# Expert steps: rows transposed as 32-bit words of two halves, 6 transposes in place of 11, each between two products

## The diff under test

Two neighbouring 16-bit halves are taken as one 32-bit word. Four transposes of 128 by 128 words, with a float32 identity, replace the eight of the gathered rows. For h, the high and the low half of its first 128 columns are written interleaved and turned as words by one transpose; its last 64 columns, high and low, still go by one 16-bit transpose. After a transpose of words the halves of one kind stand in every second column, so the products read their stationary operand with a step of two, and the host lays the gate and up weights out in that order. The transposes are no longer together: three of the gathered rows and two of h stand after the matmuls of the down product, and the fourth of the rows after the first matmul of gate and up.

```diff
-                copy(hs[:, s.slot(2), 0:INTER], hf[:, s.slot(2), :]).then_inc(hhi_done, 1)
+                copy(hs[:, s.slot(2), 0:2 * INTER:2], hf[:, s.slot(2), :]).then_inc(hhi_done, 1)
...
-                V.tensor_tensor(hs[:, s.slot(2), 2 * P:3 * P], hf[:, s.slot(2), 0:P], hs[:, s.slot(2), 0:P], ALU.subtract).then_inc(hlo_done, 1)
+                V.tensor_tensor(hs[:, s.slot(2), 1:2 * P:2], hf[:, s.slot(2), 0:P], hs[:, s.slot(2), 0:2 * P:2], ALU.subtract).then_inc(hlo_done, 1)
...
+            def part_of_x(s, px, k):
+                at = (2 * px + k // 2) * 2 * P
+                return xt[:, s.slot(2), at + k % 2:at + 2 * P:2]
...
-                        last = mm(ps[:, s.slot(2), 0:2 * INTER], xt[:, s.slot(2), at:at + P], w[:, cols], start=(m == 0), stop=(m == 3 * KT - 1))
+                        last = mm(ps[:, s.slot(2), 0:2 * INTER], part_of_x(s, px, k), w[:, cols], start=(m == 0), stop=(m == 3 * KT - 1))
+                        if m == 0:
+                            turn_x(s + 1, 3)
...
-            def transpose_x(s):
...
-                for n in range(8):
-                    last = nc.tensor.transpose(ps[:, 2 + s.slot(2), :].bitcast(F16)[:, n * P:(n + 1) * P], xg[:, s.slot(GROUP), n * P:(n + 1) * P], ident)
...
+            def turn_x(s, n):
...
+                cols = slice(n * P, (n + 1) * P)
+                part = nc.tensor.transpose(ps[:, 2 + s.slot(2), cols], xg_words[:, s.slot(GROUP), cols], ident32[:, :])
...
+            def turn_h(s, n):
...
+                    nc.tensor.transpose(ps[:, 4 + s.slot(2), 0:P], hs_words[:, s.slot(2), :], ident32[:, :])
+                else:
+                    nc.tensor.transpose(ps[:, 4 + s.slot(2), :].bitcast(F16)[:, 2 * P:3 * P], hs[:, s.slot(2), 2 * P:4 * P:2], ident).then_inc(ht_mm, 1)
...
+                high, low, rest = h[:, 0:2 * P:2], h[:, 1:2 * P:2], h[:, 2 * P:3 * P]
...
+                mm(y, high, w_hi[:, bass.ds(d0, T)], start=True, stop=False)
+                if h_too:
+                    turn_h(s + 1, 0)
+                mm(y, high, w_lo[:, bass.ds(d0, T)], start=False, stop=False)
+                if h_too:
+                    turn_h(s + 1, 1)
+                mm(y, low, w_hi[:, bass.ds(d0, T)], start=False, stop=False)
+                if x_too:
+                    turn_x(s + 5, 0)
+                mm(y, rest, w_hi[:, bass.ds(d1, T)], start=False, stop=False)
+                if x_too:
+                    turn_x(s + 5, 1)
+                mm(y, rest, w_lo[:, bass.ds(d1, T)], start=False, stop=True).then_inc(d_mm, 1)
+                if x_too:
+                    turn_x(s + 5, 2)
```

More of the change, by code:

```diff
@@ L212, in xattn_moe @@
         xg = pr[:, :, :].bitcast(F16)
+        xg_words = pr[:, 0:GROUP, :]
         xt = o_raw[:, 0, :, :].bitcast(F16)
@@ L216, in xattn_moe @@
         hf = rope_b[:, :, 0:INTER]
-        hs = rope_s[:, :, :].bitcast(F16)[:, :, 0:2 * INTER]
-        ht = x2[:, :, :].bitcast(F16)[:, :, 0:3 * P].rearrange("p r (b t) -> p r b t", b=3)
+        hs = rope_s[:, :, :].bitcast(F16)[:, :, 0:4 * P]
+        hs_words = rope_s[:, :, 0:P]
+        ht = x2[:, :, :].bitcast(F16)[:, :, 0:3 * P]
         ps = ctxs.enter_context(nc.psum_tensor("ps", [P, 8, T], F32))
@@ L982, in read_ht @@
                 need(act, d_mm, s.count(1, 0) if not isinstance(s.k, int) or s.count(1) > 1 else 0)
-                copy(ht[:, s.slot(2), :, :], ps[:, 4 + s.slot(2), :].bitcast(F16)[:, 0:3 * P].rearrange("p (b t) -> p b t", b=3)).then_inc(ht_out, 1)
+                copy(ht[:, s.slot(2), :], ps[:, 4 + s.slot(2), :].bitcast(F16)[:, 0:3 * P]).then_inc(ht_out, 1)
             def read_xt(s):
@@ L1479, in low_of_h @@
                 dve.wait_ge(hhi_done, s.count(1, 1))
-                V.tensor_tensor(hs[:, s.slot(2), 2 * P:3 * P], hf[:, s.slot(2), 0:P], hs[:, s.slot(2), 0:P], ALU.subtract).then_inc(hlo_done, 1)
-                V.tensor_tensor(hs[:, s.slot(2), INTER:2 * P], hf[:, s.slot(2), P:INTER], hs[:, s.slot(2), P:INTER], ALU.subtract).then_inc(hlo_done, 1)
+                V.tensor_tensor(hs[:, s.slot(2), 1:2 * P:2], hf[:, s.slot(2), 0:P], hs[:, s.slot(2), 0:2 * P:2], ALU.subtract).then_inc(hlo_done, 1)
+                V.tensor_tensor(hs[:, s.slot(2), 2 * INTER:4 * P:2], hf[:, s.slot(2), P:INTER], hs[:, s.slot(2), 2 * P:2 * INTER:2], ALU.subtract).then_inc(hlo_done, 1)
             splits, places = {}, {}
@@ L1871, in gate_up @@
                     for px, w in ((HI, w_hi), (HI, w_lo), (LO, w_hi)):
-                        at = (px * KT + k) * P
-                        last = mm(ps[:, s.slot(2), 0:2 * INTER], xt[:, s.slot(2), at:at + P], w[:, cols], start=(m == 0), stop=(m == 3 * KT - 1))
+                        last = mm(ps[:, s.slot(2), 0:2 * INTER], part_of_x(s, px, k), w[:, cols], start=(m == 0), stop=(m == 3 * KT - 1))
+                        if m == 0:
+                            turn_x(s + 1, 3)
                         m += 1
@@ L1875, in gate_up @@
                 last.then_inc(gu_mm, 1)
-            def transpose_x(s):
-                pe.wait_ge(gathered[s.slot(GROUP)], s.rounds(GROUP, 16, 16))
-                need(pe, xt_out, s.count(1, -1))
-                for n in range(8):
-                    last = nc.tensor.transpose(ps[:, 2 + s.slot(2), :].bitcast(F16)[:, n * P:(n + 1) * P], xg[:, s.slot(GROUP), n * P:(n + 1) * P], ident)
[L1882 to L1891, removed]
@@ L1893, in down @@
-            def down(s, slot):
+            def turn_x(s, n):
+                if not s.live():
+                    return
+                if n == 0:
+                    pe.wait_ge(gathered[s.slot(GROUP)], s.rounds(GROUP, 16, 16))
+                    need(pe, xt_out, s.count(1, -1))
+                cols = slice(n * P, (n + 1) * P)
+                part = nc.tensor.transpose(ps[:, 2 + s.slot(2), cols], xg_words[:, s.slot(GROUP), cols], ident32[:, :])
+                if n == KT - 1:
+                    part.then_inc(xgt_mm, 1)
@@ new lines, in turn_h @@
+            def turn_h(s, n):
+                if not s.live():
+                    return
+                if n == 0:
+                    pe.wait_ge(hlo_done, s.count(2, 2))
+                    need(pe, ht_out, s.count(1, -1))
+                    nc.tensor.transpose(ps[:, 4 + s.slot(2), 0:P], hs_words[:, s.slot(2), :], ident32[:, :])
+                else:
+                    nc.tensor.transpose(ps[:, 4 + s.slot(2), :].bitcast(F16)[:, 2 * P:3 * P], hs[:, s.slot(2), 2 * P:4 * P:2], ident).then_inc(ht_mm, 1)
@@ L1894, in down @@
+            def down(s, slot, x_too=True, h_too=True):
                 pe.wait_ge(ht_out, s.count(1, 1))
@@ L1896, in down @@
                 y = ps[:, 6 + s.slot(2), :]
-                h = ht[:, s.slot(2), :, :]
+                h = ht[:, s.slot(2), :]
+                high, low, rest = h[:, 0:2 * P:2], h[:, 1:2 * P:2], h[:, 2 * P:3 * P]
                 d0, d1 = slot + DOWN, slot + (DOWN + T)
[L1899 to L1903, removed]
+                mm(y, high, w_hi[:, bass.ds(d0, T)], start=True, stop=False)
[13 more added lines that the diff above has]
+                    turn_x(s + 5, 2)
             slots = (SLOTS - 1) * WCOLS
@@ L1914, in step @@
                     down_slot, = fields(pe, last, SLOT, 1, slots)
[L1915 to L1918, removed]
                 if last.live():
                     down(last, down_slot)
+                else:
+                    if (s + -1).live():
+                        turn_h(s + -1, 0)
+                        turn_h(s + -1, 1)
+                    for n in range(3):
+                        turn_x(s + 3, n)
                 if first.live():
                     gate_up(first, gate_slot)
+                else:
+                    turn_x(s + 3, 3)
             def tail(end):
                 slot, = fields(pe, end + -2, SLOT, 1, slots)
-                transpose_h(end + -1)
-                down(end + -2, slot)
+                down(end + -2, slot, x_too=False)
                 slot, = fields(pe, end + -1, SLOT, 1, slots)
-                down(end + -1, slot)
+                down(end + -1, slot, x_too=False, h_too=False)
             step_loop(pe, step, tail)
@@ L1959, in _layout @@
     gp, up, dn = f("L0_ffn_w_gate_proj"), f("L0_ffn_w_up_proj"), f("L0_ffn_w_down_proj")
-    gu = np.concatenate([gp, up], axis=1).transpose(0, 2, 1).reshape(E, KT, P, 2 * INTER).transpose(0, 2, 1, 3).reshape(E, P, -1)
+    gu = np.concatenate([gp, up], axis=1).transpose(0, 2, 1).reshape(E, KT // 2, P, 2, 2 * INTER).transpose(0, 2, 1, 3, 4).reshape(E, P, -1)
     dt = dn.transpose(0, 2, 1)
```

## The computation

```python
x = x + _L0_xattn_ref(_layernorm(x, axis=-1), ctx_2048, ...)
x = x + _L0_ffn_ref(_layernorm(x, axis=-1), gate_w, w_gate_proj, w_up_proj, w_down_proj)
...
# _L0_ffn_ref: 32 experts, 8 chosen for a row, hidden width 512, inner width 192
masked_w, _count = _masked_routing(x @ gate_w.T)
g = jnp.einsum('th,eih->tei', x, w_gate_proj)
u = jnp.einsum('th,eih->tei', x, w_up_proj)
h = jax.nn.silu(g) * u
h = h * masked_w[:, :, None]
out = jnp.einsum('tei,ehi->th', h, w_down_proj)
```

## Where the time went without the edit

| | |
|---|---|
| median of 3 runs | 1093.58 us (1091.89 to 1094.2) |
| profiled execution, span | 1091.3 us |
| TensorE matmuls busy | 999.5 us, 92% of the span |
| ScalarE busy | 771.1 us, 71% |
| GpSimd busy | 747.1 us, 68% |
| VectorE busy | 701.7 us, 64% |
| mean granted TensorE clock | 0.966 of full speed |
| transposes of gathered rows (L1881) | 1184, mean 220 ns from start to modelled end |
| transposes of h (L1889, L1890, L1891) | 148 each, mean 219 to 220 ns |

### One profiled run, no edit

How to read it: one execution, slowest core, us unless ns; L and a number is a source line. 1 busy time by engine, 2 the same in 40 slices (tenths; PEclk the granted TensorE clock), 3 DMA queues, 4 the chain that set the end, 5 groups by cost and what they waited for, 6 DMA issues and landing times.

```text
span 1091.3 us, 29745 instructions
## 1 busy us (share of the span) xinstructions
PE 999.5 (92%) x7228; PEld 478.8 (44%) x7229; DVE 701.7 (64%) x1349; ACT 771.1 (71%) x1791; POOL 747.1 (68%) x675
## 2 busy tenths in 40 slices
PE   6689999999999999993499999999999999999995
PEld 2222222222222222231366666666666666666662
DVE  4778899999999988886354555453553554553521
ACT  2278888888888887781367667767677776677673
POOL 5434577777777774457467777777777777777774
PEclk9599999999999999996699999999999999999998
DMA  5524444444344333320588789898789898889673
GB/s 169 159 70 123 139 130 129 126 132 120 118 126 130 119 109 115 98 96 22 173 217 215 212 204 241 216 216 219 198 201 238 215 223 213 218 194 233 119 144 58
DMA packets 88948, 174.56 MB, mean 160 GB/s; under 512 B 23754, under 2 KB 40698, under 8 KB 84786
## 3 DMA queue, kind: packets, MB, share of 16 engines
q0 software_dynamic: 38144, 74.53, 32.0%
q1 hardware_dynamic: 50736, 99.26, 28.5%
q10 hardware_dynamic: 4, 0.02, 0.0%
HBM read 117.26 MB, written 61.58 MB: 164 GB/s over the span
## 4 chain that ended last, share of the span: by engine, by line
PE 41%; issue 4%; DVEq 3%; DVE 2%; DMA 1%; ACTq 1%; ACT 1%; POOL 1%; POOLq 0%; SPq 0%
PE ps L1873 22%; PE ps L1881 5%; PE ps L1899 2%; PE ps L1901 2%; PE ps L1903 2%; PE ps L1902 2%; PE ps L1900 2%; DVEq L374 2%; DVE w_lo L1463 1%; PE ps L1889 1%; DVE w_hi L1458 1%; PE ps L1891 1%; PE ps L1890 1%; ACTq L374 1%; POOL expert_rows L627 0%
## 5 line engine op out<-in xcount | busy, mean ns | idle before, releaser
L1086 DVE TENSOR_REDUCE mx<-ps 128x2 f32<-128x1024 f32 x256 | 303.9, 1222 | 33.9 <-PE ps L1845 29.9
L1873 PE MATMUL ps<-w_hi,o_raw 128*128 x1184 | 313.5, 327 | 0.0
L787 POOL DMA_INDIRECT out<-v,s_idx x148 | 248.2, 1677 | 94.1 <-ACT g_idx L803 41.5
L813 ACT ACTIVATE pr<-ps 128x512 f32<-128x512 f32 x512 | 278.6, 603 | 45.8 <-PE ps L1822 44.6
L766 POOL DMA_INDIRECT pr<-normalised_tokens,g_idx x150 | 163.0, 1087 | 51.8 <-issue 21.7
L1873 PE MATMUL ps<-w_lo,o_raw 128*128 x592 | 193.4, 327 | 0.0
L803 ACT ACTIVATE o_raw<-ps 128x1024 f16<-128x1024 f16 (+1 forms) x180 | 171.9, 955 | 1.3 <-PE ps L1881 1.1
L627 POOL DMA_INDIRECT expert_rows<-rows,rowi x128 | 129.1, 1008 | 38.3 <-issue 37.3
L1873 PEld LDWEIGHTS ps<-w_hi,o_raw 128*128 128x128 f16 x1184 | 116.1, 98 | 84.5 <-issue 0.7
L1475 DVE SCALAR_TENSOR_TENSOR rope_b<-rope_a,stacks,ps 128x192 f32<-128x192 f32 x148 | 60.6, 410 | 142.8 <-ACT rope_a L973 103.9
L1834 PE MATMUL ps<-pr,v 128*32 128x512 f32 x1024 | 136.4, 605 | 0.4 <-issue 0.3
(11 more groups left out here) (177 smaller groups left out, 1476.8 us busy)
## 6 DMA issues: line engine op xcount, KB each, us to landing
stage<-in_expert_w SPq DMA_DIRECT2D x32, 1280.0 KB
stacks<-qk_parts SPq DMA_DIRECT2D x128, 96.0 KB
w_lo<-in_x SPq DMA_DIRECT2D x32, 256.0 KB, 2.9
w_lo<-in_ctx SPq DMA_DIRECT2D x32, 256.0 KB, 5.7
qk_parts<-qk SPq DMA_DIRECT2D x32, 256.0 KB
qk_parts<-qk SPq DMA_DIRECT2D x32, 128.0 KB
out<-x SPq DMA_DIRECT2D x16, 256.0 KB, 4.8
normalised_tokens<-x2s SPq DMA_DIRECT2D x16, 256.0 KB, 2.5
```

The costliest lines, as they stand in the source:

```text
L787: nc.gpsimd.indirect_dma_start(out_rows, bass.IndirectOffsetOnAxis(s_idx[:, s.slot(4), 0:1], 0), y_sb[:, s.slot(4), :], None, bounds_check ...
L813: nc.scalar.activation(pr[:, n % 8, :], bank(f"s{n}"), ACT.Exp, scale=DH ** -0.5).then_inc(exp_done, 1)
L1086: V.tensor_reduce(mx[:, b.slot(2), at:at + 3:2, tile], bank(f"m{n}"), AXX, ALU.max).then_inc(mx_done, 1)
L1873: last = mm(ps[:, s.slot(2), 0:2 * INTER], xt[:, s.slot(2), at:at + P], w[:, cols], start=(m == 0), stop=(m == 3 * KT - 1))
```

## Expected

TensorE was taken as the limit, at 3.65 us a turn; over 148 turns the transposes added 4 us at 0.118 us each (26 us at 0.148 us), all else nothing: 1097 us, between 1055 and 1118 us.

## Measured

Change in run time: +1.1%.

The changed kernel takes 1104.8 us (1102.39 to 1106.15, 4 runs) beside 1092.97 us for the kernel before on the same chip: a ratio of 1.0108, 95% interval 1.0095 to 1.012. It is slower by some 12 us.

What follows compares the result with a forecast made beforehand.

Steps and rivals of the forecast that it cites:

- Half as many transposes at twice the price save nothing: TensorE's loop turn: five word transposes and one 16-bit one make 0.65 to 0.80 us, against about 0.62 us for eleven.
- fours ahead of the loop: Existing 32-bit transposes before the loop, timed from first of four to next matmul: 0.118 to 0.148 us each.
- The later copy "has slack, and so costs nothing": ScalarE in the loop: copying the turned rows later costs nothing as long as TensorE stays the limit.
- The strided writes: ScalarE's strided writes in the loop: they have slack and cost nothing as long as TensorE stays the limit.
- The way to a faster kernel that the prediction held strongest: TensorE's loop: word transposes at 0.056 us, 0.28 us less a turn, ending near 1053 or 1060 us; faster had 0.40.

## Review

### Why the time rose

**The main cause.** The transposes of the gathered rows were moved from the head of the turn to between the products, and the last of the four now comes behind a matmul of gate and up. ScalarE, which works in order, copies the rows once the fourth is done, waits for it (43.1 us in the loop, where the kernel before has no such wait in its list), and does the high half of h behind that copy; VectorE's low half comes 0.88 us later behind gate and up (3.78 us before, 4.66 us after), and with it the start of its next weight split. In turns where VectorE splits an expert's weights at the start of a group of four, that uses up the slack and TensorE waits: 15.0 us of excess in the first 140 turns (what they take beyond 140 ordinary turns) against 4.3 us.

With the word transposes kept and only put back to the head of the turn the kernel took 1092.99 us; with 16-bit transposes at the new places it took 1104.32 us, against 1104.8 us for the whole change. With ScalarE's order changed instead, and TensorE's untouched, no wait for VectorE was left in the list and the median was 1094.13 us (two of ten executions stayed above 1100 us, for a reason not known). With only the four transposes of the rows put back it took 1093.9 us, and with only those of h put back 1107.03 us.

A smaller part comes from the new place of the transposes of h, which lets TensorE ask for h 0.23 us earlier in the turn than before. An estimate from the kernel with only those of h put back, where h was asked for 0.22 us earlier still and a pair of turns lost 1.63 us in place of 1.42 us: about 0.2 us of the 0.94 us that a pair lost more (0.48 us before, 1.42 us after). The kernel with only the rows' transposes put back gains by the same thing: its h was 0.27 us earlier than in the change, and asked for 0.44 us later.

**"Half as many transposes at twice the price save nothing": right in kind.** The prediction put a word transpose at 0.118 us or more, from fours ahead of the loop, and added 4 us to 26 us for it. It takes 0.11 us, in a row of four as well as between products, so five of them and a 16-bit one cost a little less than the eleven did: the ordinary turn went from 3.643 to 3.631 us, 1.8 us saved in all. The fours ahead of the loop had the way in and out in their price: inside both of them the starts are 0.109 us apart, in the trace of the kernel before. Five at that price and one 16-bit transpose make 0.60 us, which would have put the sum at some 2 us less than before. The Trainium skill, TensorE: Matmul & The Clock Gate, section Terms, says that the transpose mode is 4 times faster for FP32; no run here has FP32 transposes with and without it, and beside the 16-bit ones of this case the words take twice as long, so the measured price decides.

**The later copy "has slack, and so costs nothing": this is the step that failed.** The prediction saw that ScalarE would copy the rows later, and took it to have slack as long as TensorE stays the limit; the only number it gave for ScalarE was a mean, 72 us busy in 100. But what mattered was the slack of the chain from ScalarE's copy by the high half of h to VectorE in the turns with a weight split at the start of a group, where a pair of turns already lost 0.48 us (median) in the kernel before. In those turns there was none. The waits of TensorE for VectorE's low half, 1.6 us in 5 places, stood in the trace of before and told so. The strided writes, the other half of this step, did cost nothing: with the words at the head of the turn ScalarE's and VectorE's strided writes are all there, h comes 0.12 us later than before (3.90 us behind gate and up), and the time is that of before. The Trainium skill, PSUM — Partial Sum Buffer, section Engine vs sequencer instructions, says that the queues of ScalarE and VectorE are strictly first in, first out; the trace agrees: the high half of h starts behind the copy, and changing that order alone brought VectorE's split in the nine groups forward by 2.0 us against the change.

**The forecast of 1097 us** was thus on the right side by luck: it gave the same chance to faster and to slower, 0.40 each, and laid a rise of 4 us to the transposes, which saved 1.8 us. The rise came from the stalls, which its sum put at nothing: 10.7 us in the loop, and 3.4 us more that the last turns lost. The way to a faster kernel that the prediction held strongest, that a product hides a weight load which sets the price of a word transpose, is refuted: 0.44 us for four in a row, 0.11 us for one between two products.

**What stays open.** The last seven turns cost 3.4 us more than before. There TensorE stood still for 2.2 us (the profile names nothing that it waited for), and the clock fell to half a little later. Windows of the changed kernel and then of the kernel before, at the same turns:

```profile
1073.00:1076.00 3.00, 0.77 (x6) 0.25 (x3) 0.85 (x3) 1.04 (x5) 2.39 (x3) 1.00 0.83 134
1077.00:1080.00 3.00, 3.00 (x11) 1.63 (x10) 0.00 (x0) 1.44 (x3) 0.00 (x0) 0.50 0.81 117
```

```profile
1066.00:1068.00 2.00, 0.69 (x12) 0.62 (x12) 0.41 (x1) 0.33 (x1) 1.70 (x2) 1.00 0.91 153
1068.00:1071.00 3.00, 3.00 (x21) 1.68 (x18) 0.29 (x1) 2.12 (x5) 0.29 (x1) 1.00 0.84 144
```

At the granted clock of 0.50, the 1.2 GHz level, TensorE did 11 matmuls in 3 us, and 21 in 3 us at 1.00. In the trace the low clock lasts 3.41 us, which costs about 1.7 us of work. Before, the gap at this place is shorter, 1.31 us, and the clock stays up. With 16-bit transposes at the new places the gap is 2.29 us, with only those of h put back 2.14 us, and the clock fell as well; with the words at the head of the turn the gap is 1.40 us, with only those of the rows there 1.60 us, and with ScalarE's order changed 2.18 us, and the clock stayed up in all three. So the longer gap comes with the new places; what TensorE waited for in it, and why the clock fell behind three of the four long gaps, was not found.

### What to carry to other kernels

Moving work on the limiting engine without making it longer still moves when its results are ready: look for who copies them, what stands behind that copy in the copying engine's order, and which engine waits for that. Mean busy shares don't show such slack; the short waits that the limiting engine already has do, since a chain that stalls now and then has none left in those turns. And price an operation in a row of its kind inside the stretch, from start to start, since a short burst elsewhere has the entry into it in its price.

### What was not expected of the hardware

A transpose of 128 by 128 words costs 0.11 us whether it stands among its like or between products, so interleaving buys TensorE nothing here: its weight load, 143 ns against 98 ns for 16 bits, doesn't show in the distance between starts. The products' stationary operand with a step of two still loads in 98 ns. The Trainium skill, TensorE: Matmul & The Clock Gate, section Weight-path perf modes — Fast Weight Load (FWL) and DoubleRow, says that the fast load is off for FP32 and that its columns may be packed or strided; the two durations agree with it.
